# Attention output, reciprocals, residual and bias: sixteen operations from VectorE to GpSimd, with the order of work listed anew

## The chip, the cores and the metric

The kernel runs on one core of a Trainium2 chip. The time is device microseconds of one execution; the runs before give a median of 738.4 us. The profile is of one other execution, taken by the hardware profiler, and its times are counted from its first instruction.

## The reference, cut to what matters

The input has 4 sequences of 1024 rows of 128. Three blocks follow each other, each on a layer norm of its input: a feed-forward block with a router (weight 0.5), attention with 16 heads of 8 (rotary positions, ALiBi bias), and the same feed-forward block again.

```python
x = x + 0.5 * ffn(layernorm(x))
x = x + attn(layernorm(x))        # softmax(q k + bias) v, then @ proj_w.T + proj_b
x = x + 0.5 * ffn(layernorm(x))

def ffn(x):
    # 8 experts in 2 groups: sigmoid scores, one group kept, two experts chosen
    routed = ...                  # relu(x fc1 w1)^2 w2 fc2, weighted by the scores
    shared = relu(x @ up_w.T) ** 2 @ down_w.T
    return routed + shared
```

## The kernel before, in words

**Jobs.** The 4096 rows are eight chunks of 512. Sixteen jobs do the feed-forward work: A0 to A7 are the first block on each chunk (and then queries, keys and values), C0 to C7 are the last block on each chunk. A C job is what the change calls a merging job: before its own norm it has to merge the attention into the residual. For that SP loads three things (the chunk's x after the first block, the attention's unnormalised sums `o_in`, and the reciprocals of the softmax's denominators `rden`, line 947 on). Then `normalise_o` (line 1673) multiplies `o_in` by `rden` and adds the projection's bias to x; `project` (line 1211) multiplies by the projection on TensorE into `bank_h`; `merge` (line 1681) adds that to x on VectorE. Then come the layer norm (`norm_statistics`, the moments, `power` on GpSimd, line 1587, `norm_centre`, line 1710), the turn (`turn`, line 1242: four transposes on TensorE, taken out of PSUM as a high part by ScalarE, line 1456, and a low part by VectorE, line 1718), the gate matmuls, the routing in five parts on VectorE, and eight hidden tiles of 512 columns (`hidden`, line 1274). Each tile is rectified by ScalarE, scaled by the router's coefficients on VectorE if it belongs to the experts, squared by GpSimd (`square`, line 1593), and goes into 4 output matmuls (`outputs`), in all 32 to a job. `residual` (line 1845) ends the job.

**Attention.** 228 steps run through 32 groups of four heads. In each, TensorE makes scores (line 1148), ScalarE takes the exponential (line 1565), VectorE multiplies the blocks on the diagonal by a factor (`diagonal`, line 1961, operation at 1968), and TensorE weighs the values (line 1169). There is one buffer for scores, so the scores of a step wait for the exponential of the step before. The weighted sum of step n stands at step n + 2 (`LAG`, lines 516 to 520), that of the last step at one more. At the end of a group VectorE copies the accumulator (`read_acc`, line 1955, operation at 1959).

**The order of work.** Each engine's program is one list, written out step by step: steps 0 to 215 are the head (jobs A0 and A1), steps 216 to 443 the attention, and the steps behind that only order what is left of C6 and C7. `PLAN` (line 583) says for each job at which step each part stands on its engine; `front` holds the steps of the load (SP), of `normalise_o` and of `project`, `norm` those of statistics, centre and turn, and for C7 `last` those of the last group's own seven parts. Within a step each engine has a fixed order of parts. A part has no time of its own: it starts when what stands in front of it on its engine is through and its semaphores are reached. `WARM` (line 519) puts matmuls into the list that compute nothing that is used; they write `bank_h` and wait until what was there before is read (`keep_warm`, line 1198, operation at 1201). The last group of attention is normalised and projected on its own (`spread_shares`, `normalise_last`, `project_last`, `merge_last`, lines 1228, 1693, 1234, 1697) and so C7 multiplies only 96 of 128 rows in `normalise_o`.

GpSimd's list before holds the powers, the squares of the hidden tiles, the squares and low parts of queries and keys, and four roots. A second program of the whole computation stands behind a flag (`second_path`); it is for attention logits outside a bound.

Of the kernel before, what the change touches and what calls it, by code (L numbers as in the profile page):

```python
# [24 lines left out]
ALU = mybir.AluOpType  # L25
# [3 lines left out]
P = 128  # L29
BATCH, SEQ, DIM = 4, 1024, 128  # L30
HEADS = 16
HD = DIM // HEADS
# [483 lines left out]
LAGS = tuple(int(lag) for lag in "22222222222222222222222222222222222222222222222222222222222222222222222222222222222222222222222222222222222222222222222222222222222222222222222222222222222222222222222222222222222222222222222222222222222222222222222222222222222222")  # L516
WARM_PREPARED = 10
HEAD_WARM = {33: 4, 156: 5, 163: 4, 191: 5}
WARM = {216: 3, 346: 1, 372: 1, 377: 2, 412: 1, 455: 1, 456: 1, 459: 7, 462: 8}
# [11 lines left out]
class Job:  # L531

    def __init__(self, index, kind, chunk, plan):
# [67 lines left out]
        202), square_qk=(182, 203), largest=(198, 218), statistics=3, moments=16, power=21, take_xt=35,  # L601
        take_low=37, bound=218, minus=218, fill=219))),
    ("A", 2, dict(front=(-1, 0, 0), norm=(101, 118, 122), gate=(218, 218, 218, 218), route=(218, 223, 223, 223,
        223), coef=223, hidden=(214, 214, 218, 218, 219, 219, 219, 219, 221, 221, 222, 222, 223, 223, 224, 224),
        spread=(224, 226, 227, 228), outs=(219, 219, 219, 220, 220, 220, 221, 221, 221, 221, 222, 222, 225, 225,
# [3 lines left out]
    ("A", 3, dict(front=(-2, -1, 0), norm=(216, 223, 225), gate=(231, 231, 231, 231), route=(232, 234, 234, 235,  # L609
        237), coef=240, hidden=(232, 232, 233, 233, 234, 234, 235, 235, 236, 236, 242, 242, 243, 243, 246, 246),  # L610
        spread=(241, 242, 244, 246), outs=(237, 237, 237, 237, 237, 237, 239, 239, 240, 240, 242, 242, 243, 244,
        244, 244, 245, 245, 245, 245, 245, 245, 247, 247, 247, 247, 247, 247, 247, 247, 247, 247), residual=249,
# [5 lines left out]
        265, 265, 265, 265, 265, 265, 265, 265, 266, 266, 266, 266, 266, 267, 267, 267, 267, 267), residual=267,  # L618
        norm2=(269, 271, 272), qk=(274, 274, 275, 275, 276, 276, 277, 277), value=(278, 278, 278, 278),
        norms=(280, 281))),  # L620
    ("A", 5, dict(front=(0, -1, 0), norm=(253, 259, 267), gate=(269, 269, 269, 269), route=(272, 273, 274, 278,
        278), coef=279, hidden=(270, 270, 271, 271, 272, 272, 273, 273, 279, 279, 282, 282, 283, 283, 284, 284),
        spread=(280, 282, 283, 284), outs=(275, 275, 275, 275, 276, 276, 276, 276, 277, 277, 278, 278, 280, 280,
# [146 lines left out]
def first_path(nc, sem, env, block):  # L770
# [17 lines left out]
    with own:  # L788
# [797 lines left out]
        def _(pool):  # L1586
# [1464 lines left out]
```

## Time and profile before

| | us |
|---|---|
| median of 3 runs | 738.4 (737.02 to 742.9) |
| the profiled execution | 740.8 |
| its span, first to last instruction | 738.9 |
| TensorE matmuls busy | 696.0 |
| ScalarE busy | 542.4 |
| VectorE busy | 433.8 |
| GpSimd busy | 205.5 |

A busy engine is one with an instruction in it; matmuls overlap each other and their weight loads. Idle time of an engine costs something only where the work that ends last stands behind it. The granted clock of TensorE was 0.986 of full speed in the mean.

### The profile page before, as it was taken

What the parts mean: (1) busy time and instruction counts of PE and PEld (TensorE: products, weight loads), DVE (VectorE), ACT (ScalarE), POOL (GpSimd) and SP (SyncE); (2) the same over time, 40 slices, a digit from 0 to 9 for tenths busy, and PEclk for the clock granted to TensorE, in tenths of its full rate; (3) what the DMA queues carried; (4) which work ended last, traced back from release to release, by engine and by line L of the source; (5) the groups of instructions that cost most, each with busy time, mean ns of one, the idle gap of its engine ahead of it and who ended that gap; (6) DMA issues with size and microseconds to landing.
All of it is one profiled execution on the core that took longest, in us unless ns stands there. A gap on an engine that the chain in (4) does not pass through costs nothing.

```text
span 738.9 us, 14172 instructions
## 1 busy us (share of the span) xinstructions
PE 696.0 (94%) x5403; PEld 376.4 (51%) x5403; DVE 433.8 (59%) x1162; ACT 542.4 (73%) x471; POOL 205.5 (28%) x174
## 2 busy tenths in 40 slices
PE   6998899999999999999999999999998999998987
PEld 4785544454544444455545445454444344543576
DVE  3678635646767758647478583474554454535555
ACT  3776688777778678778787797777886888787614
POOL 1115323332242332343323223223122131230320
PEclk9999899998999999999999999999999999999999
DMA  8013522121354231204123102032422000010100
GB/s 266 1 30 92 173 53 69 29 90 40 92 134 103 67 91 33 70 26 117 42 63 93 50 20 87 7 101 60 106 48 59 8 5 5 24 51 20 37 16 19
DMA packets 41005, 46.07 MB, mean 62 GB/s; under 512 B 9186, under 2 KB 27210, under 8 KB 40802
## 3 DMA queue, kind: packets, MB, share of 16 engines
q1 hardware_dynamic: 39058, 43.70, 21.5%
q10 hardware_dynamic: 1872, 1.39, 0.6%
q8 instruction: 45, 0.74, 0.4%
q14 instruction: 30, 0.25, 0.1%
HBM read 25.48 MB, written 19.32 MB: 61 GB/s over the span
## 4 chain that ended last, share of the span: by engine, by line
PE 71%; ACT 15%; DVE 7%; issue 3%; POOL 1%; POOLq 0%; DVEq 0%; ACTq 0%
PE f_acc L1169 20%; PE f_bank_o L1322 14%; ACT weights L1565 14%; PE f_scores L1148 13%; PE f_bank_h L1119 12%; PE f_bank_c L1300 2%; PE f_acc L1322 1%; PE f_scores L1119 1%; PE f_bank_h L1360 1%; PE f_bank_h L1216 1%; PE f_bank_c L1258 1%; PE f_bank_c L1270 1%; PE f_bank_c L1260 1%; PE f_bank_h L1201 1%; DVE f_hid L1831 1%
## 5 line engine op out<-in xcount | busy, mean ns | idle before, releaser
L1565 ACT ACTIVATE weights<-f_scores 128x2048 f32<-128x2048 f32 (+6 forms) x220 | 400.3, 1819 | 107.8 <-PE f_scores L1148 104.2
L1169 PE MATMUL f_acc<-weights,v_res 128*9 128x512 f32 (+7 forms) x1920 | 233.2, 563 | 3.2 <-DVE f_o_out L1959 2.5
L1322 PEld LDWEIGHTS f_bank_o<-w_out,f_hid 128*128 128x128 f32 x928 | 118.6, 192 | 70.6 <-issue 62.8
L1322 PE MATMUL f_bank_o<-w_out,f_hid 128*128 128x128 f32 x928 | 134.8, 284 | 1.5 <-DVE f_hid L1831 1.0
L1148 PE MATMUL f_scores<-q_op,k_full 25*128 25x512 f32 (+10 forms) x1344 | 116.7, 390 | 16.8 <-ACT weights L1565 11.0
L1968 DVE TENSOR_TENSOR weights<-weights,ediag 128x512 f32<-128x512 f32 x128 | 95.2, 746 | 47.2 <-ACT weights L1565 44.4
L1604 POOL TENSOR_TENSOR f_hid<-f_hid,f_relu 128x512 f32<-128x512 f32 x52 | 75.7, 1458 | 151.9 <-DVE f_hid L1831 151.9
L1148 PEld LDWEIGHTS f_scores<-q_op,k_full 25*128 25x128 f32 (+1 forms) x1344 | 56.5, 184 | 79.8 <-ACT weights L1565 52.7
L1604 POOL TENSOR_TENSOR f_hid<-f_relu 128x512 f32<-128x512 f32 x52 | 58.6, 1126 | 135.5 <-ACT f_relu L1480 135.5
L1119 PE MATMUL f_bank_h<-xn_t,w_hi 128*128 128x512 f32 x224 | 82.8, 451 | 2.2 <-DVE xn_t L1720 2.2
L1480 ACT ACTIVATE f_relu<-f_bank_h 128x512 f32<-128x512 f32 x106 | 63.2, 597 | 19.4 <-PE f_bank_h L1119 19.1
L1119 PEld LDWEIGHTS f_bank_h<-xn_t,w_hi 128*128 128x128 f32 x224 | 34.1, 191 | 78.0 <-issue 45.6
L1831 DVE TENSOR_TENSOR f_hid<-f_relu,f_bank_c 128x512 f32<-128x512 f32 x54 | 37.0, 685 | 62.4 <-PE f_bank_c L1300 22.1
L1590 POOL TENSOR_TENSOR rstd<-veps,minus_half 128x4 f32<-128x4 f32 x23 | 24.4, 1062 | 132.4 <-DVE veps L456 132.4
L1169 PEld LDWEIGHTS f_acc<-weights,v_res 128*9 128x9 f32 x1920 | 30.1, 89 | 53.7 <-issue 44.2
L1119 PE MATMUL f_bank_h<-xn_t,w_lo 128*128 128x512 f32 x112 | 45.1, 403 | 0.0
L1959 DVE COPY f_o_out<-f_acc 128x512 f32<-128x512 f32 x32 | 22.0, 687 | 21.0 <-PE f_acc L1169 20.6
L1620 POOL TENSOR_TENSOR f_squares<-f_roped 128x512 bf16<-128x512 f32 x16 | 19.3, 1206 | 50.8 <-DVE f_roped L1887 41.4
L1300 PE MATMUL f_bank_c<-f_coef_t,spread_rows 128*128 128x512 f32 x58 | 26.5, 457 | 0.0
L1119 PEld LDWEIGHTS f_bank_h<-xn_t,w_lo 128*128 128x128 f32 x112 | 21.4, 192 | 5.0
L1912 DVE TENSOR_REDUCE norm_max<-f_bank_h 16x1 f32<-16x512 f32 x12 | 8.1, 679 | 26.2 <-PE f_bank_h L1373 26.2
L1119 PE MATMUL f_bank_h<-f_xn_t,w_hi 128*128 128x512 f32 x48 | 17.2, 439 | 0.1
(253 smaller groups left out, 739.4 us busy)
## 6 DMA issues: line engine op xcount, KB each, us to landing
q_parts<-f_parts SPq DMA_DIRECT2D x18, 256.0 KB
k_parts<-f_parts SPq DMA_DIRECT2D x18, 256.0 KB
q_op<-q_parts SPq DMA_DIRECT2D x48, 96.0 KB
k_full<-k_parts SPq DMA_DIRECT2D x48, 96.0 KB
o_scratch<-f_o_out SPq DMA_DIRECT2D x124, 18.0 KB
x_ln<-in_L_attn_x_dram SPq DMA_DIRECT2D x8, 256.0 KB, 3.2
rope<-const_rope SPq DMA_DIRECT2D x1, 2048.0 KB, 10.8
x_scratch<-f_res SPq DMA_DIRECT2D x8, 256.0 KB, 2.4
```

Of the source, the lines that this page charges most:

```text
L1119: last = nc.tensor.matmul(out[:, at], w[:, col:col + P], x_t[:, part, at], start=(i == 0), stop=(i == 2))
L1148: last = nc.tensor.matmul(scores[:, j, at + lo:at + hi], k_full[rows, g, kt * P:(kt + 1) * P], q_op[rows, g, CHUNK * half + lo:CHUNK * hal ...
L1169: last = nc.tensor.matmul(acc[BLOCK * j:BLOCK * j + VW, 0:cols], v_res[:, c // HALVES, kt, col:col + VW], weights[:, n % WEIGHTS, j, at:at ...
L1300: nc.tensor.matmul(spread_bank(job, m), spread_rows[:, m * P:(m + 1) * P], coef_t[:, :], start=True, stop=True).then_inc(spread, 1)
L1322: last = nc.tensor.matmul(made[:, t * P:(t + 1) * P], hid[:, m, t * P:(t + 1) * P], w_out[:, m, :], start=(m == 0 and t == (2 * side if jo ...
L1480: nc.scalar.activation(relu_tile(job, m), hidden_bank(job, m), ACT.Relu).then_inc(relu_ready, 1)
L1565: nc.scalar.activation(weights[:, n % WEIGHTS, :, cols], scores[:, :, cols], ACT.Exp).then_inc(exps_done, 1)
L1590: nc.gpsimd.tensor_tensor(rstd[:, which, :], veps[:, which, :], minus_half[:, :], ALU.pow).then_inc(rstd_ready[which], 1)
L1604: nc.gpsimd.tensor_tensor(hid[:, m, :], other, relu_tile(job, m), ALU.mult).then_inc(hid_ready, 1)
L1831: v.tensor_tensor(hid[:, ST + m, :], relu_tile(job, ST + m), spread_bank(job, m), ALU.mult).then_inc(scaled_ready, 1)
L1959: v.tensor_copy(o_out[:, :], acc[:, :]).then_inc(acc_read, 1)
L1968: v.tensor_tensor(at, at, ediag[:, GH * g:GH * (g + 1), :], ALU.mult).then_inc(diag_done, 1)
```

## The change

`normalise_o` moves from VectorE's program to GpSimd's with the same wait for the loads, the same operands and the same two semaphores (`o_ready` for the projection, `biased` for the merge). In GpSimd's list it stands behind the power of its job and ahead of the squares of its job in one step; since the jobs are gone through in order, other jobs' parts of that step stand ahead of or behind it. `PLAN`, `LAGS` and `WARM` are new lists: five of the 228 weighted sums (steps 102, 182, 210, 213 and 215 of the attention, three of them with a block on the diagonal) stand one step behind their scores instead of two; the warming matmuls are 28 instead of 25, and the 20 of the end stand at steps 467 to 494. The steps behind 443 have larger numbers now, which only order the work.

```diff
-WARM = {216: 3, 346: 1, 372: 1, 377: 2, 412: 1, 455: 1, 456: 1, 459: 7, 462: 8}
+WARM = {216: 3, 346: 1, 371: 1, 377: 2, 412: 1, 467: 4, 480: 1, 486: 7, 494: 8}
...
-    ("C", 0, dict(front=(257, 264, 268), norm=(277, 285, 288), gate=(290, 290, 290, 290), route=(292, 292, 292,
+    ("C", 0, dict(front=(257, 262, 268), norm=(277, 285, 288), gate=(290, 291, 291, 291), route=(292, 292, 292,
...
-    ("C", 2, dict(front=(314, 314, 321), norm=(336, 348, 359), gate=(361, 361, 361, 361), route=(360, 364, 364,
+    ("C", 2, dict(front=(314, 312, 321), norm=(336, 350, 359), gate=(361, 361, 361, 361), route=(361, 361, 364,
...
-    ("C", 3, dict(front=(363, 367, 370), norm=(373, 375, 376), gate=(378, 378, 378, 378), route=(379, 379, 382,
+    ("C", 3, dict(front=(364, 368, 370), norm=(373, 375, 376), gate=(378, 378, 378, 378), route=(379, 379, 382,
...
-    ("C", 4, dict(front=(377, 384, 393), norm=(394, 397, 397), gate=(400, 400, 400, 400), route=(402, 403, 403,
+    ("C", 4, dict(front=(377, 383, 392), norm=(394, 397, 397), gate=(398, 401, 401, 401), route=(402, 402, 402,
...
-    ("C", 5, dict(front=(394, 398, 399), norm=(406, 407, 414), gate=(416, 416, 416, 416), route=(415, 415, 415,
+    ("C", 5, dict(front=(391, 397, 400), norm=(406, 407, 414), gate=(416, 416, 416, 416), route=(416, 417, 417,
...
-    ("C", 6, dict(front=(427, 430, 432), norm=(433, 434, 437), gate=(438, 438, 438, 438), route=(438, 438, 438,
+    ("C", 6, dict(front=(428, 428, 431), norm=(433, 434, 437), gate=(438, 438, 438, 438), route=(438, 438, 438,
...
-    ("C", 7, dict(front=(448, 450, 451), last=(448, 448, 449, 450, 451, 453, 460), norm=(460, 462, 462),
-        gate=(465, 468, 468, 468), route=(464, 467, 467, 470, 470), coef=475, hidden=(464, 464, 465, 465, 469,
+    ("C", 7, dict(front=(442, 458, 461), last=(448, 452, 455, 458, 461, 467, 488), norm=(488, 497, 497),
+        gate=(505, 508, 508, 508), route=(505, 521, 521, 532, 532), coef=539, hidden=(505, 505, 508, 508, 517,
...
@@ GpSimd's program
+            def normalise_o(job):
+                c = job.chunk
+                pool.wait_ge(in_loaded, 48 * (c + 1))
+                rows = slice(0, HD * KEPT) if job.ends else slice(0, P)
+                nc.gpsimd.tensor_tensor(o_in[rows, :], o_in[rows, :], rden[rows, :], ALU.mult).then_inc(o_ready, 1)
+                nc.gpsimd.tensor_tensor(x[:, c % 2], x[:, c % 2], proj_bias[:, :].unsqueeze(1).broadcast_to([P, TILES, DIM]),
+                                        ALU.add).then_inc(biased, 1)
...
                 if step == job.at["power"]:
                     power(job, 0)
+                if not job.first and step == job.normalise:
+                    normalise_o(job)
...
@@ VectorE's program
-            def normalise_o(job):
-                c = job.chunk
-                dve.wait_ge(in_loaded, 48 * (c + 1))
-                rows = slice(0, HD * KEPT) if job.ends else slice(0, P)
-                v.tensor_tensor(o_in[rows, :], o_in[rows, :], rden[rows, :], ALU.mult).then_inc(o_ready, 1)
-                v.tensor_tensor(x[:, c % 2], x[:, c % 2], proj_bias[:, :].unsqueeze(1).broadcast_to([P, TILES, DIM]),
-                                ALU.add).then_inc(biased, 1)
...
-                if not job.first and step == job.normalise:
-                    normalise_o(job)
```

The other entries of `PLAN` move mostly by one step. Of those that the prediction speaks of: A5's third routing part from step 274 to 273; the load of C1 stays at 283 with `normalise_o` at 303 as before; in C7 the first gate part (step 505) now stands in front of the second hidden tile (508), the turned coefficients (539) behind two more output matmuls.

## Rows read from the trace of the kernel before

**Rows 1.** The page, part 1: busy us (share of the span) and count of each engine.

```profile
PE 696.0 (94%) x5403; PEld 376.4 (51%) x5403; DVE 433.8 (59%) x1162; ACT 542.4 (73%) x471; POOL 205.5 (28%) x174
```

**Rows 2.** The page, part 4: the chain that ended last, shares by engine.

```profile
PE 71%; ACT 15%; DVE 7%; issue 3%; POOL 1%; POOLq 0%; DVEq 0%; ACTq 0%
```

**Rows 3.** Stages: start:end, length, busy of PE, PEld, DVE, ACT, POOL, clock, DMA, GB/s.

```profile
170.00:696.00 526.00, 506.53 (x4126) 249.11 (x4118) 310.30 (x788) 412.62 (x310) 152.19 (x122) 0.99 0.22 58
...
714.80:718.20 3.40, 3.37 (x11) 2.84 (x12) 0.69 (x1) 0.60 (x1) 0.00 (x0) 0.53 0.00 0
...
168.50:172.00 3.50, 2.17 (x26) 1.21 (x23) 2.98 (x8) 3.14 (x3) 0.00 (x0) 0.98 0.16 35
172.00:178.80 6.80, 6.80 (x42) 4.25 (x40) 4.72 (x23) 3.17 (x4) 2.02 (x2) 0.51 0.29 77
```

**Rows 4.** The page, part 5: costliest groups; busy, mean ns | idle before, releaser.

```profile
L1565 ACT ACTIVATE weights<-f_scores 128x2048 f32<-128x2048 f32 (+6 forms) x220 | 400.3, 1819 | 107.8 <-PE f_scores L1148 104.2
L1169 PE MATMUL f_acc<-weights,v_res 128*9 128x512 f32 (+7 forms) x1920 | 233.2, 563 | 3.2 <-DVE f_o_out L1959 2.5
```

**Rows 5.** Timeline 704 to 719 us: start, length, engine, line, operation [idle before, releaser].

```profile
704.97 1.58 POOL L1604 TENSOR_TENSOR f_hid<-f_hid,f_relu 128x512 f32<-128x512 f32 x1 [1.21 <-DVE f_hid L1831]
705.32 1.77 DVE L1678 TENSOR_TENSOR f_x<-f_x,proj_bias 128x512 f32<-128x512 f32 x1
...
707.64 1.06 PE L1216 MATMUL f_bank_h<-proj_t,f_o_in 96*128 96x128 f32 x8
...
708.80 0.69 DVE L1685 TENSOR_TENSOR f_x<-f_x,f_bank_h 128x512 f32<-128x512 f32 x1 [0.27 <-PE f_bank_h L1216]
...
709.55 2.35 PE L1201 MATMUL f_bank_h<-w_hi 128*128 128x512 f32 x9
710.05 0.69 DVE L1701 TENSOR_TENSOR f_x<-f_x,f_scores 128x512 f32<-128x512 f32 x1 [0.56 <-PE f_scores L1238]
...
714.83 1.12 PE L1247 MATMUL f_scores<-ident,xn 128*128 128x128 f32 x4 [2.93 <-DVE xn L1667]
...
715.60 3.19 PE L1201 MATMUL f_bank_h<-w_hi 128*128 128x512 f32 x8
...
716.61 0.69 DVE L1720 TENSOR_TENSOR xn_t<-f_scores,xn_t 128x512 fp32r<-128x512 f32 x1 [1.84 <-ACT xn_t L1454]
...
718.62 0.63 PE L1119 MATMUL f_bank_h<-xn_t,w_hi 128*128 128x512 f32 x2
```

**Rows 6.** Groups by line, of VectorE, the two operations of normalise_o.

```profile
L1678 DVE TENSOR_TENSOR f_x<-f_x,proj_bias 128x512 f32<-128x512 f32 x8 | 6.5, 817 | 0.0
...
L1677 DVE TENSOR_TENSOR f_o_in<-f_o_in,f_rden 128x512 f32<-128x512 f32 (+1 forms) x8 | 5.5, 682 | 1.2 <-DMA f_rden<-rden_scratch 1.2
```

**Rows 7.** Timeline 237 to 243 us: GpSimd, VectorE, TensorE.

```profile
237.33 1.04 POOL L1604 TENSOR_TENSOR f_hid<-f_relu 128x512 f32<-128x512 f32 x1 [2.34 <-ACT f_relu L1480]
...
237.40 1.01 DVE L1743 TENSOR_TENSOR f_pair_sum<-f_sfc 128x24 f32<-128x24 f32 x1
...
242.29 0.54 PE L1169 MATMUL f_acc<-weights,v_res 128*9 128x208 f32 x8 [1.29 <-DVE f_o_out L1959]
```

**Rows 8.** Line 1604, GpSimd: min/median/max ns of a form; idle before, us and times.

```profile
L1604 POOL TENSOR_TENSOR f_hid<-f_hid,f_relu x52: 1262/1562/2812, 102.2 to 705.0; 128x512 f32<-128x512 f32 x52
...
  DVE f_hid L1831: 151.9, 45
  ACT f_relu L1480: 135.5, 49
```

**Rows 9.** Timeline of GpSimd, 349 to 357 us.

```profile
349.80 1.40 POOL L1590 TENSOR_TENSOR rstd<-veps,minus_half 128x4 f32<-128x4 f32 x1 [3.00 <-DVE veps L456]
354.82 1.28 POOL L1604 TENSOR_TENSOR f_hid<-f_hid,f_relu 128x512 f32<-128x512 f32 x1 [3.62 <-DVE f_hid L1831]
```

**Rows 10.** Line 1968, VectorE, the multiplication on the diagonal: min/median/max ns.

```profile
L1968 DVE TENSOR_TENSOR weights<-weights,ediag x128: 623/685/2912, 76.2 to 694.2; 128x512 f32<-128x512 f32 x128
```

More of the change, by code:

```diff
@@ L600 @@
         take_low2=162, take_v=189, product=(173, 173, 181, 188), sums=(179, 192), high=(183, 193), low=(188,
-        202), square_qk=(182, 203), largest=(198, 218), statistics=3, moments=16, power=21, take_xt=35,
-        take_low=37, bound=218, minus=218, fill=219))),
-    ("A", 2, dict(front=(-1, 0, 0), norm=(101, 118, 122), gate=(218, 218, 218, 218), route=(218, 223, 223, 223,
+        202), square_qk=(182, 203), largest=(198, 217), statistics=3, moments=16, power=21, take_xt=35,
+        take_low=37, bound=217, minus=217, fill=218))),
+    ("A", 2, dict(front=(-1, 0, 0), norm=(101, 118, 122), gate=(218, 218, 218, 218), route=(218, 222, 223, 223,
         223), coef=223, hidden=(214, 214, 218, 218, 219, 219, 219, 219, 221, 221, 222, 222, 223, 223, 224, 224),
-        spread=(224, 226, 227, 228), outs=(219, 219, 219, 220, 220, 220, 221, 221, 221, 221, 222, 222, 225, 225,
+        spread=(224, 226, 227, 228), outs=(219, 219, 219, 219, 219, 220, 220, 220, 220, 220, 221, 222, 225, 225,
         226, 226, 227, 227, 228, 228, 228, 229, 229, 229, 229, 229, 229, 229, 230, 230, 230, 230), residual=231,
@@ L631 @@
         residual=309)),
[L632 removed]
+    ("A", 6, dict(front=(-1, 0, 0), norm=(287, 289, 304), gate=(306, 307, 307, 307), route=(308, 308, 311, 312,
         312), coef=313, hidden=(308, 308, 309, 309, 310, 310, 311, 311, 312, 312, 313, 313, 315, 315, 316, 316),
[L634 to L635 removed]
+        spread=(314, 316, 317, 318), outs=(310, 310, 311, 312, 313, 314, 314, 314, 314, 314, 315, 315, 317, 317,
+        317, 317, 317, 318, 318, 318, 318, 318, 319, 319, 319, 319, 320, 320, 320, 320, 320, 320), residual=322,
@@ L636 @@
         norm2=(322, 324, 325), qk=(327, 327, 328, 328, 329, 329, 331, 331), value=(332, 332, 332, 332),
         norms=(334, 335))),
-    ("A", 7, dict(front=(0, 2, 0), norm=(300, 310, 319), gate=(322, 322, 322, 322), route=(325, 325, 325, 326,
-        326), coef=327, hidden=(323, 323, 324, 324, 325, 325, 326, 326, 333, 333, 336, 336, 337, 337, 338, 338),
-        spread=(333, 336, 337, 338), outs=(326, 326, 326, 326, 326, 326, 331, 331, 331, 332, 333, 333, 334, 334,
+    ("A", 7, dict(front=(0, 2, 0), norm=(300, 310, 320), gate=(322, 322, 322, 322), route=(322, 324, 325, 326,
+        326), coef=330, hidden=(323, 323, 324, 324, 325, 326, 326, 326, 333, 333, 336, 336, 337, 337, 338, 338),
+        spread=(333, 336, 337, 338), outs=(326, 326, 326, 326, 326, 327, 329, 329, 330, 332, 333, 333, 334, 334,
@@ new lines @@
+    ("C", 7, dict(front=(442, 458, 461), last=(448, 452, 455, 458, 461, 467, 488), norm=(488, 497, 497),
+        gate=(505, 508, 508, 508), route=(505, 521, 521, 532, 532), coef=539, hidden=(505, 505, 508, 508, 517,
+        517, 534, 534, 537, 537, 538, 538, 538, 538, 544, 544), spread=(551, 551, 561, 561), outs=(534, 534,
+        534, 535, 537, 537, 537, 537, 538, 538, 538, 538, 538, 538, 547, 553, 556, 556, 556, 562, 562, 566, 566,
+        566, 566, 566, 566, 566, 566, 567, 567, 567), residual=569, own=dict(rectify=(505, 508, 524, 524, 531,
+        531, 539, 539), square=(524, 524, 530, 539, 539, 561, 561, 567)))),
```

71 lines of the change are left out of this document (32 added, 39 removed).

## The prediction, made before the changed kernel ran

> **What bounds the kernel now.** I read the page's busy shares first, then its chain of waits, then a table by stage, and only then single groups and timelines. The shares say that TensorE is busy 94% of 738.9 us and ScalarE 73%, VectorE 59%, GpSimd 28% [rows 1]. Of the chain that ended last 71% lies on TensorE, 15% on ScalarE, 7% on VectorE and 1% on GpSimd [rows 2]. In the table by stage, from 170 to 696 us (the attention steps with the feed-forward jobs spread over them) TensorE works 506.5 of 526.0 us [rows 3], so 19.5 us is all that any better order of the body could give back. One exponential takes 1.82 us in the mean and 220 of them ran; ScalarE's idle time in front of them, 107.8 us, was ended by TensorE's scores nearly always [rows 4]. So the body waits for TensorE, not for VectorE. Of TensorE's idle time in front of the weighted sums, 3.2 us, 2.5 us were ended by VectorE's copy of the accumulator [rows 4].
>
> The last 30 us are another matter: there one chain runs alone. GpSimd squares the last hidden tile of job C6 (704.97), VectorE scales the attention output and adds the bias, TensorE projects (707.64), VectorE merges twice (708.80, 710.05), GpSimd takes the power, VectorE centres, TensorE turns (714.83) after 2.93 us of idle time, and job C7's hidden layer begins at 718.62 [rows 5]. From 714.8 to 718.2 its granted clock is 0.53 of full speed, that is the 1.2 GHz level nearly throughout [rows 3].
>
> **Part 1: twelve microseconds leave VectorE.** Eight products at 682 ns and eight sums at 817 ns are 5.5 + 6.5 = 12.0 us [rows 6]. VectorE is idle 41% of the span [rows 1], so most of this time cost nothing. From above, the gain is the 3.1 us of idle in front of the weighted sums that VectorE ended (2.5 and 0.6) [rows 4]; from below it is nothing, or less than nothing where the new list puts other VectorE work at that place. The nearest single row is the 1.29 us that TensorE waited at 242.29 [rows 7]; the new list moves A5's third routing part one step forward there (274 to 273), past the multiplication that it used to follow, which lets the copy behind them start no earlier on balance. I take 0.5 us of gain, nearer to nothing.
>
> **Part 2: sixteen operations come to GpSimd.** The trace has no such product on GpSimd; the nearest is the square with two different inputs of the same size: 1262 ns at the least, 1562 at the median, 2812 at the most [rows 8]. So a pair costs 2.5 to 5.6 us, and I take 1.56 for the first and 1.28 for the second, 2.8 us, or 22.7 us for eight pairs. GpSimd waited 151.9 + 135.5 = 287 us in front of 94 of its 104 squares, 3.1 us at a time [rows 8]. What hides the pair is this idle time; if the cover is gone, the squares queued behind it come late, and the output matmuls wait for them. Of the seven places in the body (262, 303, 312, 368, 383, 397, 428) six lie in a stretch in which GpSimd had nothing to do; the shortest of them is that of C2 at 312, from the end of the power at 351.2 to the square at 354.8, 3.6 us for a pair of 2.8 [rows 9]. Only at 303 does a square follow at once (C0's seventh, moved back by about a pair, with its output matmuls a step behind it). The new wait for the three loads stands in front of the squares on GpSimd's queue, and I hold it for met by then: the loads' tokens move by one step or come earlier (C5's 394 to 391, C7's 448 to 442). So nothing for these seven, and at most 2.8 us for each that is wrong.
>
> The rule that speaks against this is in the Trainium skill, "GPSIMD Engine Reference", section "Specifications": GpSimd's way to the SBUF is shared with VectorE, with contention when a VectorE instruction has two SBUF inputs. The trace agrees: a small VectorE sum beside GpSimd's square at 237.33 took 1.01 us, until just after the square ended [rows 7], and the bias sum at 705.32 took 1.77 us beside a square that ended at 706.55, against 817 ns in the mean [rows 5, 6]. What it would make of the time is the first rival.
>
> **Part 3: the pair in the last job, on the path.** Before, the product and the sum were through by 707.09, and the projection began at 707.64, behind C6's output matmuls [rows 5]. Now GpSimd does them behind the square of C6's last tile, which ends at 706.55: o_ready at 706.55 + 1.56 = 708.1, bias at 708.1 + 1.28 = 709.4. The projection starts 0.46 us later than 707.64; the second projection, queued behind it, shifts by the same; the second merge starts at 710.05 + 0.46 = 710.5 (the first merge, 709.4 to 710.1, is through). Cost 0.5 us; with the shortest rows (1.26 twice) 0.2, with the longest (2.81 twice) the bias comes at 712.2 and the cost is 2.8.
>
> **Part 4: the warming matmuls.** They keep TensorE's clock up and compute nothing. Before, nine follow the second projection (709.55 for 2.35 us), then the engine idles 2.93 us, turns at the half clock in 1.12 us, and runs eight more for 3.19 us, 0.4 us apart [rows 5]. VectorE's last half of the turned tile is ready at 716.61 + 0.69 = 717.30, but the hidden layer begins at 718.62, since those eight are in front [rows 5]. The new list has 4 + 1 + 7 + 8 = 20 of them, all at steps before the turn (467 to 494; the turn is at 497), none behind. They start when the first merge is through (709.49 before, and 0.06 us later the first of them; now at 710.2), and at 2.35 / 9 = 0.26 us each they end about 715.4. The turn is ready at 714.83 + 0.5 = 715.3. So the gap closes and the turn should run at the full clock: half of 1.12 us is saved, 0.5 us, and the hidden layer starts when its tile is there: 718.62 - 717.5 (717.30 and some 0.2 us of weight load) = 1.1 us saved. Bounds: nothing if the clock is down all the same, 1.6 if all of it holds. The three additional matmuls (28 instead of 25) lie in the gap.
>
> **Part 5: the list.** Some hundred and fifty tokens of the body move, most by a step: they are the same instructions, in a place where TensorE is busy 506.5 of 526.0 us [rows 3], so I count them as nothing. Five weighted sums come a step earlier (lag 1); three of them follow VectorE's multiplication by one operation instead of a step. One multiplication is 685 ns at the median [rows 10], and one sum's eight matmuls stand in front, so at most some 0.2 us each. Bounds for the list: 3 us either way. In C7's tail gate 0 goes ahead of hidden tile 1, two output matmuls go ahead of the turned coefficients, and the spread matmuls come a little earlier: nothing, within 0.3.
>
> **Sum.** +0.5 (pair on the path) - 0.5 (turn) - 1.1 (eight matmuls) - 0.5 (VectorE) + 0 (list) = about -1.5 us (-1.6, rounded since no term is that sharp). The profiled execution took 740.8 us, its span 738.9; it would take 739.3. The median of the three runs before is 738.4, 2.4 lower, so the forecast is 736.9.
>
> **The rivals.** (A) Contention makes it slower. Place: the seven pairs in the body. Each pair holds VectorE's two-input multiplications up to 1.3 us twice; it costs where the multiplication then comes later than the 2.5 us step that the lag of 2 leaves (exponential of 1.82 us plus scores). If half of the seven cost 1.3 us each that is 4.5 us, against the tail's gain of 1.1: 738.4 + 3.4 = 741.8. For it: the held rows [rows 7] and the longest multiplication, 2912 ns [rows 10]. Against: TensorE waited only 0.6 us for 128 multiplications [rows 4], and the same collisions with squares exist today. (B) The clock falls in the last gap all the same: behind the turn TensorE now idles about 1.4 us with nothing to fill it. For it: between 168.5 and 172.0 it worked 2.17 of 3.5 us, and then 6.8 us ran at 0.51 [rows 3]. Against: at 242.29 it idled 1.29 us, with no low stretch in that place [rows 7]. A stretch like that of 714.8 to 718.2, 3.4 us at half speed, costs 1.7 us: 736.9 + 1.7 = 738.6, no change. (C) VectorE's relief is worth all of the 3.1 us: 738.4 - 1.1 - 3.1 = 734.2. Against it: idle ended by VectorE is late by other work mostly. (D) A half-speed stretch of the body (6.8 us, worth 3.4) comes or goes with the list: 733.5 or 740.3.
>
> **How the numbers follow.** The forecast 0.44, A 0.18, B 0.14, C 0.12, D 0.12. A measurement of this kernel can tell about 1% from no change, 7.4 us, so 731.0 to 745.8 is "same". Each case alone lies inside; only two together (C with D, A with a wrong pair) lie outside: faster 0.07, same 0.86, slower 0.07. The range takes in A and C, and half a spread of the three runs (737.0 to 742.9): 732.0 to 742.0.
>
> **What would show it.** Right: GpSimd busy 20 to 25 us more and VectorE 12 less; a merge in the tail 0.2 to 0.7 us later against the last squares; 20 warming matmuls in one run up to the turn; the turn in about 0.6 us; the hidden layer within 0.3 us of its tile; TensorE's idle in the body near 19 us. Wrong: a loads' wait of GpSimd in front of a square, multiplications that TensorE waits for by more than 2 us in all, low clock behind the turn, or a tail from the second merge to the end that isn't shorter than before.

## The result, and the profile after

The changed kernel takes 743.3 us in the median of 20 executions, the kernel before 738.8 in 20 beside them: ratio 1.0048, interval 1.0029 to 1.0067. That is half a per cent slower (the medians lie 4.5 us apart, the ratio amounts to 3.5), inside the 1% that the forecast called "same", but 6.4 us above the 736.9 forecast and above the range's upper end of 742.0. Ratios leave out the few executions in a slower state (one of e4_tail_pool, two of e6_pool_but_two, one of g1_gap_warm below); the medians hold them.

The profiled execution misleads at first sight. It took 737.4 us (span 735.6), less than the 740.8 (738.9) of the one before. The reason is TensorE's clock: its mean granted clock is 1.00 here, and was 0.986 there. Four stretches at the 1.2 GHz level lay in the trace before (79.7 to 86.5, 171.8 to 178.7, 673.6 to 677.0 and 714.5 to 718.0 us), and none in this one before its last 0.5 us. Ahead of step 252, where two of those stretches lie, the changed kernel's trace is 5.2 us shorter, and this hides what it loses later. Over the changed kernel's 20 executions the span goes from 735.6 to 745.5 us, and the mean clock from 1.00 down to 0.977. So two traces are compared here only by stages in which both clocks are full.

The page after, parts 1, 4 and 5 (they answer to [rows 1, 2, 4]):

```profile
PE 687.9 (94%) x5409; PEld 372.9 (51%) x5409; DVE 431.3 (59%) x1146; ACT 541.6 (74%) x471; POOL 224.2 (30%) x190
...
PE 67%; ACT 17%; DVE 7%; issue 3%; POOL 2%; POOLq 0%; DVEq 0%; ACTq 0%
...
L1565 ACT ACTIVATE weights<-f_scores 128x2048 f32<-128x2048 f32 (+6 forms) x220 | 400.1, 1819 | 110.7 <-PE f_scores L1148 106.7
L1169 PE MATMUL f_acc<-weights,v_res 128*9 128x512 f32 (+7 forms) x1920 | 230.3, 558 | 2.7 <-DVE f_o_out L1961 1.5
...
L1148 PE MATMUL f_scores<-q_op,k_full 25*128 25x512 f32 (+10 forms) x1344 | 115.6, 387 | 22.0 <-ACT weights L1565 16.7
```

Sixteen instructions went from VectorE to GpSimd (1162 to 1146, 174 to 190). GpSimd is busy 18.7 us more, but VectorE only 2.5 us less, where 12.0 were to leave it [rows 6]. ScalarE's share of the chain rose from 15% to 17%.

For the body I take the stretch from the exponential of step 252 to that of step 432. The clock is full in it in both traces. Stage tables (columns as in [rows 3]) and, under each, what TensorE waited for (us in total, times, longest), of the kernel before:

```profile
178.96:663.65 484.69, 469.67 (x3853) 233.20 (x3849) 286.21 (x709) 381.45 (x287) 143.19 (x115) 1.00 0.23 60
```

```profile
PE f_scores L1148 <- ACT weights L1565: 8.1, 17, 1.0
PE f_acc L1169 <- DVE f_o_out L1959: 2.5, 4, 1.3
PE f_bank_h L1247 <- DVE xn L1667: 0.4, 1, 0.4
```

and of the changed kernel:

```profile
173.73:662.60 488.87, 469.96 (x3860) 234.22 (x3857) 287.27 (x700) 381.16 (x287) 159.93 (x129) 1.00 0.23 59
```

```profile
PE f_scores L1148 <- ACT weights L1565: 10.9, 23, 1.1
PE f_bank_h L1247 <- DVE xn L1677: 1.5, 1, 1.5
PE f_acc L1169 <- DVE f_o_out L1961: 1.5, 2, 1.2
PE f_bank_c L1270 <- DVE f_coef_parts L1802: 0.5, 1, 0.5
```

The same work of TensorE (469.7 and 470.0 us) takes 4.2 us longer. The reader is to see where: 2.8 us more in front of scores, waiting for ScalarE, 1.1 us more for VectorE's centred tile and 0.5 for its routing coefficients, against 1.0 us less for the copy of the accumulator. The wait of 1.5 us in its timeline:

```profile
569.90 1.72 POOL L1621 TENSOR_TENSOR f_x<-f_x,proj_bias 128x512 f32<-128x512 f32 x1
...
570.42 2.06 DVE L1677 TENSOR_SCALAR xn<-f_x,mean,rstd 128x128 f32<-128x128 f32 x4
...
572.53 0.66 PE L1247 MATMUL f_bank_h<-ident,xn 128*128 128x128 f32 x4 [1.51 <-DVE xn L1677]
```

VectorE's centring of one chunk takes 2.06 us beside the bias sum of another; in the tail it takes 1.12 with GpSimd idle.

The tail of the changed kernel, timeline (answers to [rows 5]):

```profile
703.49 1.27 POOL L1604 TENSOR_TENSOR f_hid<-f_hid,f_relu 128x512 f32<-128x512 f32 x1 [0.32 <-DVE f_hid L1833]
...
704.72 1.27 POOL L1620 TENSOR_TENSOR f_o_in<-f_o_in,f_rden 96x512 f32<-96x512 f32 x1
705.94 1.27 POOL L1621 TENSOR_TENSOR f_x<-f_x,proj_bias 128x512 f32<-128x512 f32 x1
706.16 1.06 PE L1216 MATMUL f_bank_h<-proj_t,f_o_in 96*128 96x128 f32 x8
...
707.32 0.69 DVE L1687 TENSOR_TENSOR f_x<-f_x,f_bank_h 128x512 f32<-128x512 f32 x1 [0.27 <-PE f_bank_h L1216]
708.06 4.83 PE L1201 MATMUL f_bank_h<-w_hi 128*128 128x512 f32 x20
...
713.01 0.66 PE L1247 MATMUL f_scores<-ident,xn 128*128 128x128 f32 x4
...
714.33 0.69 DVE L1722 TENSOR_TENSOR xn_t<-f_scores,xn_t 128x512 fp32r<-128x512 f32 x1 [1.38 <-ACT xn_t L1454]
715.08 0.72 PE L1119 MATMUL f_bank_h<-xn_t,w_hi 128*128 128x512 f32 x2 [1.41 <-DVE xn_t L1722]
```

Twenty warming matmuls reach up to the turn. The turn takes 0.66 us instead of 1.12, as the clock is full here and was at half in the tail of before, and the hidden layer follows its tile at once. The merge at 707.32 follows TensorE's projection by 0.27 us, as it did before, so the pair on GpSimd delays nothing here. From the exponential of step 443 to the end it is 44.6 us, and was 46.6.

### The profile page after: what moved, and what is told of

Its sections match the earlier page's. It is cut to its first block, busy times and chain, and to the rows that moved or that the text cites. A ratio compares the mean times of both kernels' runs of the same rounds, so it can differ in the third digit from the quotient of the medians.

```text
span 735.6 us, 14184 instructions
## 1 busy us (share of the span) xinstructions
PE 687.9 (94%) x5409; PEld 372.9 (51%) x5409; DVE 431.3 (59%) x1146; ACT 541.6 (74%) x471; POOL 224.2 (30%) x190
## 4 chain that ended last, share of the span: by engine, by line
PE 67%; ACT 17%; DVE 7%; issue 3%; POOL 2%; POOLq 0%; DVEq 0%; ACTq 0%
PE f_acc L1169 19%; ACT weights L1565 17%; PE f_bank_o L1322 14%; PE f_scores L1148 13%; PE f_bank_h L1119 11%; PE f_bank_c L1300 2%; PE f_acc L1322 1%; PE f_scores L1119 1%; PE f_bank_h L1360 1%; DVE xn L1677 1%; DVE weights L1970 1%; PE f_bank_c L1258 1%; PE f_bank_c L1260 1%; PE f_bank_c L1270 1%; PE f_bank_h L1216 1%
## 5 line engine op out<-in xcount | busy, mean ns | idle before, releaser
L1169 PE MATMUL f_acc<-weights,v_res 128*9 128x512 f32 (+7 forms) x1920 | 230.3, 558 | 2.7 <-DVE f_o_out L1961 1.5
L1148 PEld LDWEIGHTS f_scores<-q_op,k_full 25*128 25x128 f32 (+1 forms) x1344 | 56.1, 182 | 86.5 <-ACT weights L1565 56.8
L1604 POOL TENSOR_TENSOR f_hid<-f_relu 128x512 f32<-128x512 f32 x52 | 57.1, 1098 | 127.2 <-ACT f_relu L1480 123.3
L1119 PE MATMUL f_bank_h<-xn_t,w_hi 128*128 128x512 f32 (+1 forms) x226 | 81.7, 442 | 3.6 <-DVE xn_t L1722 3.6
L1119 PE MATMUL f_bank_h<-xn_t,w_lo 128*128 128x512 f32 (+1 forms) x113 | 44.3, 392 | 0.0
L1628 POOL TENSOR_TENSOR f_squares<-f_roped 128x512 bf16<-128x512 f32 x16 | 19.0, 1189 | 46.2 <-DVE f_roped L1889 39.6
```

What stands on the lines that cost most here:

```text
L1119: last = nc.tensor.matmul(out[:, at], w[:, col:col + P], x_t[:, part, at], start=(i == 0), stop=(i == 2))
L1148: last = nc.tensor.matmul(scores[:, j, at + lo:at + hi], k_full[rows, g, kt * P:(kt + 1) * P], q_op[rows, g, CHUNK * half + lo:CHUNK * hal ...
L1169: last = nc.tensor.matmul(acc[BLOCK * j:BLOCK * j + VW, 0:cols], v_res[:, c // HALVES, kt, col:col + VW], weights[:, n % WEIGHTS, j, at:at ...
L1604: nc.gpsimd.tensor_tensor(hid[:, m, :], other, relu_tile(job, m), ALU.mult).then_inc(hid_ready, 1)
```

## The experiments

Times in us. "Body" is the stretch from step 252 to step 432, "tail" from the exponential of step 443 to the end, both read off the starts of the exponentials in each trace. A cross marks a stage with a stretch at half clock in it. The ratio is to executions of the kernel before beside it (their medians are 738.4 to 739.4 from one set of runs to the next), so ratios can be compared better than medians.

```
run                    median   ratio, interval            body      tail
before                 738.8    -                          484.7     46.6 x
changed                743.3    1.0048 [1.0029, 1.0067]    488.9     44.6
e1_list_dve            746.3    1.0091 [1.0064, 1.0119]    494.7 x   45.1
e2_pool_old_list       742.1    1.0033 [1.0008, 1.0057]    487.0     46.2 x
e3_tail_dve            737.9    0.9986 [0.9960, 1.0011]    484.7     44.9
e4_tail_pool           739.5    1.0007 [0.9979, 1.0036]    487.1     44.7
e5_list_pool_c2        737.8    1.0001 [0.9971, 1.0030]    487.3     44.8
e6_pool_but_two        738.9    1.0010 [0.9979, 1.0041]    485.5     44.6
e7_list_dve_c2_late    740.6    1.0028 [1.0003, 1.0053]    487.2     48.2 x
e8_list_lag2           741.6    1.0048 [1.0020, 1.0076]    493.0 x   44.7
f1_pool_five           736.9    0.9976 [0.9958, 0.9994]    484.6     44.7
f2_list_old_outs       743.2    1.0055 [1.0030, 1.0079]    489.8     47.9 x
f3_old_list_new_outs   743.3    1.0053 [1.0026, 1.0080]    488.3     45.1
f4_no_warm             739.7    1.0028 [1.0005, 1.0051]    485.6 x   49.4 x
g1_gap_warm            741.4    1.0036 [1.0009, 1.0063]    489.8     45.1
g2_changed_again       743.6    1.0060 [1.0031, 1.0089]    489.4 x   44.9
```

**Engine, body list and tail list, taken apart (four runs).** The first is the changed kernel with all of normalise_o on VectorE:

```diff
-                nc.gpsimd.tensor_tensor(o_in[rows, :], o_in[rows, :], rden[rows, :], ALU.mult).then_inc(o_ready, 1)
+                v.tensor_tensor(o_in[rows, :], o_in[rows, :], rden[rows, :], ALU.mult).then_inc(o_ready, 1)
```

> The table, the lags and the warming counts of the changed kernel, but all sixteen multiplications back on VectorE. Theory 1 (the new list of the body costs about 4 us at the same clock, its new tail gives 1.5 to 2 back, and the engine of the sixteen counts for nothing): 2 to 3 us above the kernel before, as the changed kernel itself. Theory 2 (the multiplications on GpSimd cost the body through the operations of VectorE beside them): within 1 us of the kernel before less the 1.5 to 2 us of the tail, so 1 to 2 us below it. Theory 3 (only the number of half-speed stretches of TensorE differs): the time follows the mean granted clock, and at one clock all kernels of this batch agree within 1 us.

It lies 7.3 us above the kernel before, at least 4 more than any of the three theories had: the body took 494.7. Up to step 314 its steps fall as in the changed kernel; then, at step 315, it loses 7.7 us at once against the old list. Its timeline there:

```profile
348.66 0.69 DVE L1677 TENSOR_TENSOR f_o_in<-f_o_in,f_rden 128x512 f32<-128x512 f32 x1 [3.30 <-DMA f_rden<-rden_scratch]
349.26 0.68 DVE L1678 TENSOR_TENSOR f_x<-f_x,proj_bias 128x512 f32<-128x512 f32 x1
349.87 1.29 DVE L1968 TENSOR_TENSOR weights<-weights,ediag 128x512 f32<-128x512 f32 x2
...
350.70 1.90 PE L1169 MATMUL f_acc<-weights,v_res 128*9 128x512 f32 x8 [4.94 <-DVE weights L1968]
```

VectorE stands 3.30 us for a load, the multiplication for the weighted sum is queued behind it, TensorE stands 4.94 us, and the weighted sum runs at half speed (1.90 us; full speed is 1.05), as a stretch at half clock from 350.2 to 357.0 us begins here; the 7.7 us include what it costs. The new table has C2's pair at step 312, two steps ahead of the load that it needs (314). So GpSimd does buy something here: the right to wait. In the changed kernel GpSimd waits 1.14 us for the load at that place, and no step is late behind it.

The second has the new engine with the old table (all rows), lags and warming counts; its edit against the changed kernel:

```diff
-    ("C", 0, dict(front=(257, 262, 268), norm=(277, 285, 288), gate=(290, 291, 291, 291),
+    ("C", 0, dict(front=(257, 264, 268), norm=(277, 285, 288), gate=(290, 290, 290, 290),
...
-WARM = {216: 3, 346: 1, 371: 1, 377: 2, 412: 1, 467: 4, 480: 1, 486: 7, 494: 8}
+WARM = {216: 3, 346: 1, 372: 1, 377: 2, 412: 1, 455: 1, 456: 1, 459: 7, 462: 8}
```

> The table, lags and warming counts of the kernel before, with only the engine of the sixteen multiplications changed to GpSimd. Theory 1: 0 within 1 us of the kernel before. Theory 2: 3 to 4 us above it. Theory 3: the same as before at one clock.

Here theory 1 falls, and theory 2 has the sign and nearly the size: ratio 1.0033, body 487.0 against 484.7. Theory 3 falls with it, as both clocks are full in these bodies. The third and fourth join the body of before to the tail of the changed kernel, and differ from each other by the engine alone. The third's edit against the kernel before (the other parts of C6 and C7 move likewise):

```diff
-    ("C", 7, dict(front=(448, 450, 451), last=(448, 448, 449, 450, 451, 453, 460),
+    ("C", 7, dict(front=(442, 458, 461), last=(448, 452, 455, 458, 461, 467, 488),
...
-WARM = {..., 412: 1, 455: 1, 456: 1, 459: 7, 462: 8}
+WARM = {..., 412: 1, 467: 4, 480: 1, 486: 7, 494: 8}
```

> The body of the kernel before (its rows, lags and warming counts up to step 443), the tail of the changed kernel behind it (the last jobs of the seventh chunk and the row of the eighth, the warming matmuls from step 444), all multiplications on VectorE. Theory 1: 1.5 to 2 us below the kernel before, as the tail was seen to give back in the two traces. Theory 2: the same. Theory 3: 0 at one clock but for the last half-speed stretch, which the warming matmuls ahead of the turn take away: 1 to 2 us below.

> As the run with the body of before and the tail of the changed kernel, and the sixteen multiplications on GpSimd. Theory 1: 1.5 to 2 us below the kernel before. Theory 2: 1 to 2 us above it (3 to 4 lost in the body, 1.5 to 2 won in the tail). Theory 3: as the run with VectorE.

The tail alone was to give 1.5 to 2 us: in the traces it gives 1.6 (46.6 to 44.9), in the medians 1.2, with an interval that holds no change. Against each other these two show the price of the engine without any other difference. By the ratios it is 1.5 us, with intervals that overlap; the traces say where it lies. From step 252 to 432 their exponentials agree within 0.02 us, step by step, but for two jumps: 1.3 us at step 267 and 1.1 at step 385. None of these steps gains. The same jumps stand in the second run, whose trace shows the cause at step 267 (timeline, VectorE, GpSimd and TensorE):

```profile
210.12 1.27 POOL L1604 TENSOR_TENSOR f_hid<-f_hid,f_relu 128x512 f32<-128x512 f32 x1
...
211.14 4.49 DVE L1970 TENSOR_TENSOR weights<-weights,ediag 128x512 f32<-128x512 f32 x1
...
211.36 1.26 POOL L1620 TENSOR_TENSOR f_o_in<-f_o_in,f_rden 128x512 f32<-128x512 f32 x1
212.59 1.26 POOL L1621 TENSOR_TENSOR f_x<-f_x,proj_bias 128x512 f32<-128x512 f32 x1
213.82 1.26 POOL L1604 TENSOR_TENSOR f_hid<-f_hid,f_relu 128x512 f32<-128x512 f32 x1
...
215.78 1.05 PE L1169 MATMUL f_acc<-weights,v_res 128*9 128x512 f32 x8 [1.24 <-DVE weights L1970]
```

The multiplication begins while GpSimd runs and ends 0.55 us behind the last of four operations in a row: 4.49 us for 0.69 us of work [rows 10]. Before the change two squares in a row held it for 2.91 us at this place, and the weighted sum was just in time; the pair makes a run of four. At step 385 a small selection takes 1.27 us (median 0.19) beside the pair, and the turned coefficients come 0.94 us late for TensorE.

The held operations read SBUF only. This view of the same run gives min/median/max ns of one line. It has the scaling (one input in PSUM) and the copy of the accumulator (from PSUM), then the multiplication:

```profile
L1833 DVE TENSOR_TENSOR f_hid<-f_relu,f_bank_c x54: 666/687/690, 44.6 to 702.9; 128x512 f32<-128x512 f32 x54
...
L1961 DVE COPY f_o_out<-f_acc x32: 669/691/693, 102.1 to 695.2; 128x512 f32<-128x512 f32 x32
...
L1970 DVE TENSOR_TENSOR weights<-weights,ediag x128: 624/685/4490, 73.4 to 693.0; 128x512 f32<-128x512 f32 x128
```

The Trainium skill, "SBUF — State Buffer", section "Who interferes with whom", states this division: a VectorE instruction with two SBUF inputs contends with a GpSimd instruction that reads SBUF, and one with at most one SBUF input, outside the two-port modes, does not. The trace agrees: the copies and the PSUM scalings never exceed 693 ns, although 17 of the 32 copies and 9 of the 54 scalings ran beside a GpSimd operation. The same section of the Trainium skill has the loser blocked for the other's whole instruction. The rows above show more: it was blocked for a run of four.

**Is it the place or the load of GpSimd?** In the fourth run's kernel two chunks (0, 4), later three (0, 4, 5), have their pair on VectorE, the rest on GpSimd:

```diff
+NORMALISE_ON_DVE = (0, 4)
...
-                if not job.first and step == job.normalise:
+                if not job.first and job.chunk not in NORMALISE_ON_DVE and step == job.normalise:
                     normalise_o(job)
...
+                if not job.first and job.chunk in NORMALISE_ON_DVE and step == job.normalise:
+                    normalise_o(job)
```

> The table of before in the body, the tail of the changed kernel, the pairs on GpSimd in all chunks but the first and the fifth, where they are on VectorE. With all eight on GpSimd, against the same table with none, the steps agreed within 0.02 us but for +1.3 us at step 267 and +1.1 us at step 385, beside a weighing of 4.49 us and a selection of 1.27 us on VectorE while GpSimd ran without a pause. Theory (GpSimd's run of operations holds up the operation of VectorE that begins beside it, and it costs where TensorE waits for that one): both are gone, every step from 250 on agrees with the run without GpSimd within 0.1 us, 0.5 to 1.2 us below before. Rival (something general about GpSimd's load): another 2 to 2.4 us appear elsewhere, 1 to 2 us above before.

Both jumps are gone, but another of 0.84 us appears at step 398, so neither side was quite right. C5's pair is there beside VectorE's centring of C4. The centring takes 2.06 us instead of 1.11, and TensorE waits 1.35 us for it instead of 0.40. With C5 on VectorE as well:

> The body of before, the tail of the changed kernel, the pairs on GpSimd in the second, third, fourth, seventh and eighth chunk, on VectorE in the first, fifth and sixth (the three where TensorE stood in the runs so far: 1.3, 1.1 and 0.8 us). Theory (a pair on GpSimd costs only where TensorE waits for the operation of VectorE that it holds up): every step from 250 to 436 within 0.1 us of the run with all eight on VectorE, nothing gained by it either: 0.5 to 1.5 us below the kernel before, the tail alone. Rival (each pair taken off one place costs at another): a new step of 0.5 us or more.

The body takes 484.6 us, and every step from 252 to 432 is within 0.05 us of the run with no pair on GpSimd. So a pair costs the body only where it meets an operation that TensorE waits for, and it gains nothing there where it doesn't. This kernel is the one version whose whole interval lies below the kernel before, by a quarter of a per cent: 0.9976, interval 0.9958 to 0.9994. Its body is that of the old list, so what it gains is the tail.

**The new list without the contention.** The table, lags and warming of the changed kernel, with GpSimd only for C2; and with none, but C2's pair back behind its load:

```diff
+NORMALISE_ON_DVE = (0, 1, 3, 4, 5, 6, 7)
```

```diff
-    ("C", 2, dict(front=(314, 312, 321), ...
+    ("C", 2, dict(front=(314, 314, 321), ...
```

> The changed kernel's table, lags and warming counts; the pair of the third chunk stays on GpSimd, the other seven pairs are on VectorE. In the run with all eight on VectorE, VectorE stood 3.30 us in front of the third chunk's pair for its load, which the new table issues two steps behind it, TensorE waited 4.94 us for a weighing queued behind, and 7.7 us were lost at that step. Theory (the wait is what costs there, and GpSimd is free to take it): the 7.7 us are gone, no step stands out any more, what is left is the slow loss of the new list, about 2.4 us over the body, so 1.5 to 2 us above the kernel before. Rival (the list's jobs around that step cost it, whoever does the pair): a loss of several us remains there, 5 to 7 us above before.

> The table of the changed kernel, all pairs on VectorE, and in the third chunk's row the pair put back from step 312 to 314, where its load is issued. Theory: the wait of 3.3 us in front of the pair shrinks to under 1 us and the 7.7 us go, 1.5 to 2 us above before, as with that pair on GpSimd. Rival (the load lands too late for step 314 as well): 2 to 4 us remain at that step.

The 7.7 us are gone in both, and the steps of their bodies agree within 0.2 us (487.3 and 487.2 in all). VectorE still waits 1.65 us for C2's load in the second, more than expected, and nothing behind it is late. The medians part, 0.6 us below the kernel before for the first, some 2 us less than was expected, and 2.1 above for the second, about where it was expected. The intervals of the two ratios overlap; the mean clock over the executions is 0.992 in the first and 0.989 in the second, whose trace has a stretch at half clock in its tail. What the list costs by itself is read from the stages. First, with the old list (all pairs on VectorE):

```profile
174.06:658.74 484.68, 469.68 (x3853) 233.17 (x3850) 288.06 (x713) 381.37 (x286) 143.17 (x115) 1.00 0.23 60
```

```profile
PE f_scores L1148 <- ACT weights L1565: 8.2, 18, 1.0
PE f_acc L1169 <- DVE f_o_out L1959: 2.5, 4, 1.3
```

and with the new (GpSimd for C2 only):

```profile
173.94:661.24 487.30, 469.85 (x3860) 234.28 (x3857) 290.75 (x712) 381.31 (x286) 144.53 (x117) 1.00 0.23 59
```

```profile
PE f_scores L1149 <- ACT weights L1566: 10.5, 22, 1.1
PE f_acc L1170 <- DVE f_o_out L1970: 1.6, 2, 1.3
```

The list costs 2.6 us at the same work. TensorE waits 2.3 us longer for ScalarE, 22 times instead of 18. I read this so: where the list leaves a step without jobs for TensorE, the exponential of that step decides its length, and the jobs crowded into the next make that one longer. That is argued from the waits: single steps come out up to 1.3 us longer or 1.1 shorter, the 2.6 us are spread over the body, and no run isolates one of them. TensorE's wait for the accumulator's copy is 0.9 us shorter, with VectorE unrelieved: that gain comes from the list.

**Which jobs of the list?** First the five one-step lags are taken back in the changed kernel: in `LAGS` the "1" of the attention steps 102, 182, 210, 213 and 215 becomes "2".

> The changed kernel with the distance between a score and its weighing at two steps everywhere, as before, instead of one step at five places. Theory (the slow loss of the list comes from where its jobs stand, not from those five): within 0.5 us of the changed kernel, step by step. Rival: the body gets 1 us or more faster.

It is not within 0.5 us, and not faster: up to step 396 the steps agree but for 320, 1.2 us shorter, and 321, 0.9 longer; from 398 to 401 it loses 3.4 us beside a stretch at half clock (576.3 to 586.5), and from 429 to 432, where three of the five lags are, another 1.1. Then the steps of the output matmuls are exchanged, both ways: those of before in the new list (GpSimd for C2 only), and the new ones in the old list (all on VectorE).

```diff
-        spread=(301, 302, 303, 305), outs=(292, 292, 292, 292, 292, 292, 298, 299, ...
+        spread=(301, 302, 303, 305), outs=(292, 292, 292, 292, 292, 292, 299, 299, ...
```

> The run with the new list and only the third chunk's pair on GpSimd, with the steps of the output matmuls (32 a chunk) put back to those of before in the body's rows; all its other jobs stay where the new list has them. Theory (the new list bunches output matmuls, so that steps without them run dry on TensorE and wait for ScalarE): TensorE's wait for ScalarE's weights falls from 10.6 us to near the 8.2 us of the old list, and the body from steps 252 to 432 from 487.3 to about 485.3 us. Rival (other jobs of the list do it): 487 us within 0.4 us.

> The run with the body of before and the new tail, all pairs on VectorE, with only the steps of the output matmuls taken from the new list. Theory: steps 252 to 432 take 1.5 to 2.5 us longer than the 484.7 us without, and the wait for ScalarE's weights grows by as much. Rival: within 0.4 us of 484.7.

The second agrees in direction and exceeds it: the new places of the output matmuls alone, in the old list, cost 3.6 us (488.3), and the wait for ScalarE grows from 8.2 to 11.6 us. But the old places in the new list don't give it back, and here the expectation failed: 489.8 instead of 485.3, with a wait for ScalarE of 11.9 us instead of 8.2, and with 3.0 us lost between steps 420 and 432 that were not lost before. The rows of the list are fitted to one another; the 2.6 us belong to the list as a whole, and to which of its moves could not be settled.

**The warming matmuls of the tail.** They are left out here, with the old list and all pairs on VectorE; they compute nothing that is kept:

```diff
-WARM = {..., 412: 1, 467: 4, 480: 1, 486: 7, 494: 8}
+WARM = {..., 412: 1}
```

> The run with the body of before and the new tail, with the warming matmuls of the tail (20) left out; they compute nothing that is kept. Theory (they hold the clock for the last chunk's turn): the turn and the hidden layer behind it run at half clock in most executions, the stretch from step 443 to the end takes 1 to 3 us longer than the 44.9 us with them. Rival (they stand only in gaps and change nothing): within 0.3 us of 44.9.

The tail takes 49.4 us instead of 44.9, and the stage in which this is lost, by the columns of [rows 3]:

```profile
706.60:720.30 13.70, 9.82 (x33) 8.27 (x34) 5.57 (x22) 4.77 (x9) 1.01 (x1) 0.50 0.00 1
720.30:724.00 3.70, 3.70 (x25) 3.30 (x25) 1.55 (x8) 1.81 (x4) 0.00 (x0) 1.00 0.02 4
```

Here TensorE idled 5.24 us ahead of the turn (in the new tail with them, 0.47 or less), and turn, gate and the first hidden tiles ran at 0.50 of the clock. Expected were 1 to 3 us; the trace says 4.5, the ratios (1.0028 against 0.9986, in two sets of runs) about 3.

**The rest: clock in the body.** The traced stages of the changed kernel sum to 2.2 us more than before (4.2 in the body less 2.0 in the tail), its executions to 3.5 (ratio 1.0048). Ten warming matmuls in its gaps from 564 to 576 us, and the changed kernel again beside it:

```diff
-WARM = {..., 377: 2, 412: 1, ...
+WARM = {..., 377: 2, 394: 3, 395: 2, 396: 3, 398: 2, 412: 1, ...
```

> The changed kernel with ten more warming matmuls in the body, which compute nothing that is kept: three at step 394, two at 395, three at 396, two at 398, where its TensorE idles by 1.09, 0.73, 1.00, 1.51 and 0.66 us between 564 and 576 us of its span. Theory (the changed kernel loses about 1 us more in the median than its stages at the full clock show, because half-speed stretches begin behind these gaps in some executions): mean clock over the executions up by 0.1 to 0.3%, the median 1 to 2 us below the changed kernel of the same batch, the stretch from step 252 to 432 within 0.5 us of its 488.9. Rival (the stretches lie anywhere, or those matmuls stand in front of work): no lower median, or a longer stretch.

> The changed kernel itself, for the comparison with the run that has ten more warming matmuls on the same chip, and for a second trace of it. Theory: about 3.5 us above the kernel before in the median, the trace again near 488.9 us from step 252 to 432 where TensorE's clock is full, and a half-speed stretch somewhere behind one of the gaps of 564 to 576 us where the first trace had none. Rival: 2.3 us above, and no stretch there.

The second trace of the changed kernel has a stretch at half clock there, as expected:

```profile
566.00:577.50 11.50, 7.23 (x74) 2.90 (x74) 6.73 (x20) 7.64 (x5) 3.52 (x3) 1.00 0.37 99
577.50:580.90 3.40, 3.40 (x18) 0.93 (x16) 1.07 (x3) 2.48 (x2) 0.00 (x0) 0.50 0.00 0
```

TensorE had worked 7.23 of the 11.5 us ahead of it. The filled gaps raised the mean clock over the executions from 0.986 to 0.992. The median is 2.2 us lower (741.4 against 743.6), although the matmuls themselves lengthen step 398 by 1.0 us. The intervals of the two ratios overlap, so this part is likely, not shown.

## Why the prediction was wrong

**Part 5, the list, counted as nothing: the largest miss.** It costs 2.6 us in the body at full clock. The bounds of 3 us either way held it, the value taken didn't. The reason given, the same instructions where TensorE is busy 506.5 of 526.0 us [rows 3], does not carry: the same instructions took TensorE 469.7 us in the old list and 469.9 in the new, and its idle time grew from 15.0 to 17.5 us. The column to look at was the wait for ScalarE in front of scores. The five one-step sums, priced at up to 0.2 us each, were not its cause: taken back, they left the body no shorter (0.8 us longer, apart from four steps beside a stretch at half clock).

**Part 2, "nothing for these seven": wrong in two of them in either list.** The pair's own price was right: 22.5 us on GpSimd for eight against 22.7 forecast, and GpSimd was idle enough. But the cover looked at was GpSimd's own queue; the cost sits on VectorE. In the old list it is 2.4 us (1.3 and 1.1), in the changed kernel 1.6 (488.9 against 487.3), 0.6 at step 385 and 1.0 at step 398: there VectorE's centring takes 2.06 us beside the bias sum and the turn waits 1.5 us for it, where rival A looked only at multiplications. Rival A had the mechanism; its price of 4.5 us was too high and its chance of 0.18 too low, with a held multiplication of 2912 ns [rows 10] and two held sums [rows 5, 7] in view. That its 741.8 us is the nearest of the rivals' times is luck in part: its 4.5 us stand for 1.6 us of contention and for 2.6 us of the list, which it did not have.

**"The wait for the loads is met by then": wrong for C2**, whose pair moved two steps ahead of its load. GpSimd waited 1.14 us for it and no step was late; on VectorE it cost 7.7 us, a stretch at half clock included. The forecast never weighed that what moves is a wait, which is what the change does best.

**Part 1, 0.5 us from VectorE's relief: none.** With only the engine changed no step of the body got shorter. VectorE was relieved of 12.0 us, but is busy only 2.5 us less: it was held for most of them elsewhere.

**Part 3, 0.5 us on the path: none.** The pair took 1.27 twice, near the lower bound, and the projection followed C6's output matmuls without a gap. Against the end of the last square the merge is 0.3 us later, as the signs had it, but only because that square is 0.3 us shorter: from its start to the merge it is 3.83 us in both traces.

**Part 4, 1.6 us: right in mechanism and size.** The tail is 1.1 to 2.0 us shorter in all eleven traces of the new tail with its warming matmuls and a full clock (44.6 to 45.1 against 46.6, and 46.2 in the run with the old list). Rival B, the clock falling behind the turn, happens in two of thirteen (48.2 and 47.9) and costs some 3 us there, nearly twice its price. The run without the warming matmuls shows that they hold the clock for the turn.

**The range.** It was to take in rival A (741.8) and half the spread of three runs (2.9), which gives 744.7 at its upper end; 742.0 was written down. The wider bound would have held the median, but by its width and not by its terms.

In sum: list +2.6 and contention +1.6 at full clock, tail -2.0 (the half-clock stretch that before has there included), so +2.2 against the forecast's -1.5. The other 1.3 us up to the ratio would have to lie in stretches at half clock. The mean clock is no lower for it: 0.988 over the changed kernel's executions, 0.988 to 0.990 over those of the kernel before in the four later sets. As the stretch in the tail is gone, others have come in its place; that they begin in the new list's gaps is made likely by the last two runs, and how much they cost stays open. Rival D, which had such stretches as chance with the list, is in this the nearer one.

## What to carry to other kernels

Before an operation is moved from VectorE to GpSimd, look at what VectorE does while it will run there, not at whether GpSimd has time: with the old list the price was paid where TensorE waited for the held operation (three of the eight pairs, each 0.8 to 1.3 us), and the other five pairs were free. That the sum of the work is the same does not make a reordering of jobs between steps free; ask for each step whether its fullest engine is still the same one, and read the wait of the usually bound engine. Where one trace has a different clock from the other, compare stages at the same clock and let the medians speak for the rest.

## What the runs showed of the hardware

In the run with the old list and the pairs on GpSimd, a VectorE operation that began beside GpSimd was held for a run of four GpSimd operations, 4.49 us, and not for one. Held were not only products of two tensors: the centring, one SBUF tensor with two numbers for each partition, took 2.06 us instead of 1.11 for four, and GpSimd itself was held at times: at 537.45 us of the same run a multiplication got in between two of its operations and took 0.90 us, and GpSimd's next took 1.74 instead of 1.26. In the tail without warming matmuls TensorE's clock fell to 1.2 GHz at 706.6 us, in the 5.24 us of idle time ahead of the turn, and stayed there until 720.3; the other stretches at 1.2 GHz inside the traces lasted 3.4 to 13.7 us.
